# A cross-attention and routed-expert layer on one core: order of the opening work and of the work around the expert table

**Profile.** The page is one execution under the profiler, slowest core; times in us unless marked ns, Lnnn a source line. Parts: engine busy times, 40 slices in busy tenths (PEclk is TensorE's granted clock), DMA queues, the critical chain, the costliest instruction groups (busy, mean ns, idle before and its releaser), DMA issues.

```text
span 345.7 us, 8798 instructions
## 1 busy us (share of the span) xinstructions
PE 330.5 (96%) x2320; PEld 295.6 (86%) x2321; DVE 255.2 (74%) x774; ACT 198.2 (57%) x512; POOL 172.1 (50%) x310
## 2 busy tenths in 40 slices
PE   5889999999999999999999999999897999999995
PEld 5778899998998999989989999988785888888784
DVE  2686877878889888888798787974584676666445
ACT  3354755867759658677586674576314555455320
POOL 7322042375665755756557524336730666666550
PEclk9999999999999999999999999999999999999998
DMA  6990614517347165173361551400422332232194
GB/s 194 303 304 10 189 38 159 183 70 237 105 134 227 42 201 170 66 235 94 142 215 54 174 150 57 113 0 23 147 78 54 86 94 83 85 91 63 47 326 160
DMA packets 45612, 44.98 MB, mean 130 GB/s; under 512 B 3088, under 2 KB 40096, under 8 KB 45584
## 3 DMA queue, kind: packets, MB, share of 16 engines
q1 hardware_dynamic: 43312, 39.97, 37.7%
q0 software_dynamic: 2272, 4.67, 4.1%
HBM read 36.87 MB, written 7.76 MB: 129 GB/s over the span
## 4 chain that ended last, share of the span: by engine, by line
PE 83%; DVE 5%; issue 3%; POOL 2%; DMA 2%; ACT 2%; SPq 1%; DVEq 0%; POOLq 0%; ACTq 0%
PE ps_o L1172 25%; PE ps_s L1136 23%; PE ps_s L1419 5%; PE ps_s L1391 3%; PE ps_s L1393 3%; PE ps_s L1392 3%; PE ps_s L1406 2%; PE ps_o L1186 2%; PE ps_q L1216 2%; PE ps_q L1149 2%; PE ps_q L1127 2%; PE ps_s L1222 2%; PE ps_s L1224 2%; PE ps_s L1223 2%; DVE probs_t_all L786 2%
## 5 line engine op out<-in xcount | busy, mean ns | idle before, releaser
L1172 PE MATMUL ps_o<-ctx_rows_all,probs_t_all 128*128 128x129 f32 (+1 forms) x832 | 100.3, 274 | 0.0
L1172 PEld LDWEIGHTS ps_o<-ctx_rows_all,probs_t_all 128*128 128x128 f32 (+1 forms) x832 | 98.1, 191 | 1.7
L1136 PE MATMUL ps_s<-q_t,ctx_raw 128*128 128x256 f32 x384 | 95.2, 380 | 1.2 <-ACT q_t L548 0.9
L1136 PEld LDWEIGHTS ps_s<-q_t,ctx_raw 128*128 128x128 f32 x384 | 68.3, 190 | 8.4 <-issue 1.5
L571 ACT ACTIVATE probs_t_all<-probs_t_all 128x512 f32<-128x512 f32 x96 | 59.2, 623 | 2.9 <-DVE probs_t_all L786 2.9
L786 DVE TENSOR_TENSOR probs_t_all<-ps_s,less_max 128x512 f32<-128x512 f32 x96 | 58.7, 677 | 0.0
L528 POOL DMA_INDIRECT token_y<-y_sorted,numbers x39 | 37.7, 967 | 33.8 <-DVE y_sorted L1070 18.3
L482 POOL DMA_INDIRECT sorted_x<-xs,row_new x32 | 32.8, 1026 | 40.1 <-DVE row_new L855 34.3
L756 DVE TENSOR_TENSOR tops<-ps_s,tops 128x512 f32<-128x512 f32 x64 | 43.9, 685 | 3.5 <-PE ps_s L1136 0.8
L582 ACT ACTIVATE spread_max<-ident,neg_max 128x128 fp32r<-128x128 f32 x32 | 11.1, 394 | 34.4 <-DVE neg_max L776 34.4
L718 ACT ACTIVATE ctx_raw<-ps_s 128x256 f32<-128x256 f32 x39 | 14.9, 383 | 27.2 <-PE ps_s L1393 27.2
(11 more groups left out here) (170 smaller groups left out, 648.4 us busy)
## 6 DMA issues: line engine op xcount, KB each, us to landing
ctx_raw<-ctx_t SPq DMA_DIRECT2D x16, 800.5 KB, 6.3
ctx_rows_all<-ctx_n SPq DMA_DIRECT2D x16, 768.0 KB
x_sorted<-sorted_x SPq DMA_DIRECT2D x39, 64.5 KB
w_raw<-expert_gu SPq DMA_DIRECT2D x8, 256.0 KB, 4.4
probs_t_all<-token_y SPq DMA_DIRECT2D x4, 512.0 KB, 5.9
out<-X SPq DMA_DIRECT2D x7, 256.0 KB, 3.0
X<-x SPq DMA_DIRECT2D x1, 1536.0 KB, 9.5
token_y<-y_sorted,numbers POOLq DMA_INDIRECT x39, 2.2
```

The source lines that it names most:

```text
L1136: last = pe.matmul(ps_s[:, c * T * 128:(c + 1) * T * 128], ctx_raw[par][:, c * 128:(c + 1) * 128], q_t[par][:, :], start=True, stop=True)
L1172: last = pe.matmul(ps_o[:, t * A:(t + 1) * A], probs_t[par][0:n, c, t, :], ctx_rows[par][0:n, c, :], start=(c == 0), stop=(c == KC - 1))
```

**Old kernel.**

| | us |
|---|---|
| median of three runs | 349.21 |
| profiled execution | 347.5 |
| its span | 345.7 |
| TensorE busy | 330.5 (96%) |
| VectorE busy | 255.2 (74%) |
| first scores on TensorE start | 10.69 |
| scores of the second batch start | 22.43 |
| TensorE idle between 256.0 and 262.4 | 2.45 |
| one `down` of a group (16 instructions) | 1.78 |
| first product of the expert tiles starts | 262.36 |
| TensorE behind the expert tiles starts | 324.29 |
| last addition starts | 342.03 |

**Task.**

```python
# x [16,256,128], ctx [16,1601,128], 8 experts, 256 hidden columns
x = x + tanh(g_xattn) * (softmax(q(layernorm(x)) @ k(ctx).T / sqrt(128)) @ v(ctx) @ Wo.T + bo)
h = layernorm(x)                          # second norm
logits = h @ router_w.T; top = max(logits); e = argmax(logits)
moe = expert[e](h * sigmoid(top))         # silu(gate) * up, then down, of one expert for each token
shared = (silu(h @ Sg) * (h @ Su)) @ Sd   # of every token
out = x + tanh(g_ffn) * (moe + shared)
```

**Change tried.** At the begin, `number_rows` (the empty rows) goes behind the first two norms' factors on GpSimd; ScalarE keeps the first query ahead of norming batch 1; VectorE takes the statistics of batch 1 ahead of the folded weights and those of batch 2 at the end of its first step; batch 2 is normed in ScalarE's second step instead of its first.

Later, VectorE ends the expert table ahead of the second half of group 2 and of the shared additions; `gate` and `up` of group 4 go ahead of the expert tiles, in TensorE's work between the table and the tiles, and its `down` behind them; the `down` of group 3 goes behind the first two turns of sorted tiles; `gate` of group 5 takes the place of that of group 4 at the end of the tiles.

```diff
 # GpSimd
+                if type(b) is int and b == 1:
+                    add_bias(2)
-                if has(2):
+                if has(2) and not starting(b):
                     add_bias(b + 2)
-            number_rows()
             reciprocal_std(0, 0)
             reciprocal_std(1, 1)
+            number_rows()
 # ScalarE
                     keep_tops(b)
+                if type(b) is int and b == 1:
+                    normalize(2, 0)
...
-                if has(2):
+                if has(2) and not starting(b):
                     normalize(b + 2, par)
...
-            normalize(1, 1)
             act.wait_ge(S["fold_ready"], 2)
             keep_query(0, 0)
+            normalize(1, 1)
...
-            for g in range(3, FIRST):
+            for g in range(3, FIRST + 1):
                 wide_silu(g, 0)
                 wide_silu(g, 1)
 # VectorE
-                if starting(b):
-                    dve.wait_ge(S["ld_x_next"], 16)
-                    statistics(2, 0)
                 if has(0):
                     more_tops(b, 1)
...
                     choose(b - 3, 1 - par)
+                if starting(b):
+                    dve.wait_ge(S["ld_x_next"], 16)
+                    statistics(2, 0)
...
+            statistics(1, 1)
             dve.wait_ge(S["fold_done"], 1)
...
-            statistics(1, 1)
             dve.wait_ge(S["gates_ready"], 1)
...
             wide_hidden(2, 0)
             find_experts()
+            sum_before()
+            find_tiles()
             wide_hidden(2, 1)
             add_shared(1)
-            sum_before()
-            wide_hidden(3, 0)
-            find_tiles()
-            wide_hidden(3, 1)
-            add_shared(2)
-            for g in range(4, FIRST):
+            for g in range(3, FIRST + 1):
                 wide_hidden(g, 0)
-                add_shared(g - 1)
                 wide_hidden(g, 1)
-            add_shared(FIRST - 1)
...
             for m in range(2):
                 stage_sorted(m, m, m)
+            for g in range(2, FIRST):
+                add_shared(g)
 # TensorE
+            gate(2, 0)
             turn_xn2(B - 1, 1)
-            gate(2, 0)
+            up(2, 0)
             logits(B - 1)
-            up(2, 0)
             gate(2, 1)
...
             down(1)
-            for g in range(3, FIRST):
-                gate(g, 0)
-                up(g, 0)
-                gate(g, 1)
-                up(g, 1)
-                down(g - 1)
-            down(FIRST - 1)
+            gate(3, 0)
+            gate(3, 1)
+            up(3, 0)
+            gate(FIRST, 0)
+            gate(FIRST, 1)
+            up(3, 1)
+            down(2)
+            up(FIRST, 0)
+            up(FIRST, 1)
...
-                    gate(FIRST, 0)
+                    gate(FIRST + 1, 0)
...
-                    gate(FIRST, 1)
+                    gate(FIRST + 1, 1)
...
+                    if type(m) is int and m == 2:
+                        wait(pe, "wide_added", FIRST)
...
                 turn_sorted(m, m, 0)
-            pe.wait_ge(S["wide_added"], FIRST)
+            down(FIRST - 1)
+            pe.wait_ge(S["wide_hid"], FC * (FIRST + 1))
             over_items(pe, NJ, item)
...
-            up(FIRST, 0)
-            up(FIRST, 1)
-            for g in range(FIRST + 1, GROUPS):
+            down(FIRST)
+            up(FIRST + 1, 0)
+            up(FIRST + 1, 1)
+            for g in range(FIRST + 2, GROUPS):
                 gate(g, 0)
```

More of the change, by code:

```diff
@@ L48, in flamingo_layer @@
     DEPTH = 4
-    assert FIRST >= 4 and GROUPS - FIRST >= 2 and G * 128 == BANK and G == 2 * T and NJ > 3 * DEPTH
+    assert FIRST == 4 and GROUPS - FIRST >= 3 and G * 128 == BANK and G == 2 * T and NJ > 3 * DEPTH
     assert (E - 1) * REGION < 256
@@ L726, in _ @@
             over_items(act, NJ, item)
-            for g in range(FIRST, GROUPS):
+            for g in range(FIRST + 1, GROUPS):
                 wide_silu(g, 0)
@@ L1079, in add_experts @@
                 dve.tensor_tensor(rows, rows, y_token[:, G * i:G * (i + 1), :], ALU.add).then_inc(S["out_ready"], 1)
-            wide_hidden(FIRST, 0)
-            wide_hidden(FIRST, 1)
             for g in range(FIRST + 1, GROUPS - 1):
```

**Forecast.** TensorE was taken to bound the kernel nearly everywhere, the change acting where it does not. 349.2 less 1.0 at the begin, less 2.0 around the table, and 0.3 for slips, gave 346.5 us, range 344.8 to 348.5.

**Outcome.** New time over old: 0.9959, so close to no change.

The changed kernel took 347.05 us, the median of 14 executions (345.89 to 348.02), against 348.55 us for the kernel before in 14 executions on the same chips (347.62 to 349.37). The ratio is 0.9959, with a 95% interval of 0.9944 to 0.9975: about 1.4 us faster, half of the 2.7 us that were forecast.

What follows compares the result with a forecast made beforehand.

Steps and rivals of the forecast that it cites:

- The part around the expert table: Around the table: group 4's four products fill TensorE's idle time, 2.8 us less behind the experts, 0.8 given back, net about 2.0.
- the begin: At the kernel's start: earlier first scores and batch 2's statistics off VectorE's path to the first maximum, 1.0 us gained.
- The query ahead of the norming: At the begin: no wait behind batch 1's norming (0.88 us), first norm about 0.4 us earlier; scores about 1.2 us earlier.
- An earlier table buys nothing by itself: Around the table: the first sorted load waits for the stores of empty rows, landing at 258.7, so an earlier table gains nothing.
- The start of the experts: Behind the table: first expert product at 263.2 instead of 262.36 us, 0.8 us given back.
- The stall of the second gate: Ahead of the experts: group 4's second gate stalls about 1.5 us, as group 2's second half stands behind the table.
- The chain at the end: At the end: returned rows and last additions shift with the experts' end but had slack against TensorE.
- The chances: For the whole kernel: faster 0.67, within half a per cent 0.25, slower 0.08.

**Why half of the forecast gain came.**

**The main cause.** The part around the expert table gained 0.9 us instead of the 2.0 us forecast, and the begin at most the 0.9 us that it gains when TensorE is at full pace there, instead of 1.0. Around the table, four products moved ahead of the experts make the end 2.3 us shorter instead of 2.8, in the mean of three traces against five, and 1.4 us instead of 0.8 are given back because the experts start later. That leaves 0.9 us net, and 0.5 us when the fall of TensorE's clock in two of the five is taken out; how much of the time won comes from the moved products and how much from the clock is open, as said below. Run by themselves, the begin took 347.96 us (ratio 0.9984, 0.9966 to 1.0001) and the table with the experts 347.90 us (0.9973, 0.9958 to 0.9988); the product of the two ratios is 0.9957, that of the whole change 0.9959.

**The query ahead of the norming: right, with a condition that was missed.** The forecast had the scores 1.2 us earlier, 0.4 of it by an earlier first norm, and 1.0 us of that lasting. With the begin alone changed the norm started 0.24 us earlier (6.40 against 6.64 us), the scores 0.90 us earlier (9.79 against 10.69 us) and the tokens were counted 0.92 us earlier (249.16 against 250.08 us). But the durations were taken from one trace in which TensorE was at full pace by then. In the profiled execution of the whole change, eight filler products (whose result is not used) took 1.06 instead of 0.61 us and the query 1.16 instead of 0.67 us, and the scores started at 10.71 us. With the table part alone changed, TensorE was as slow, and the scores of the old begin started at 11.22 us: at that pace the new begin gained 0.51 us there and 0.34 us by the count of the tokens. With six more filler products at the start the changed kernel ran them in 0.61 and 0.67 us, and took 346.44 us (ratio 0.9933, 0.9911 to 0.9954).

**An earlier table buys nothing by itself: held.** The table was done at 255.71 instead of 257.05 us, and the first sorted tile's load was issued at 258.95 against 258.93 us.

**The start of the experts: mis-sized.** Forecast was 0.8 us later (263.2 instead of 262.36 us). The stall of the second gate was right: 1.5 us forecast, 1.62 measured. The experts started at 263.72 us, 1.36 us later; measured from the count of the tokens the delay was 1.4 us in the mean of three traces against five. With all of group 4 and the down of group 3 ahead of the experts, the chain there runs through VectorE and TensorE instead of the stores of the empty rows.

**The chain at the end, said to have slack against TensorE: this step failed.** The forecast let the end shrink by the full 2.8 us of TensorE's work that left it. TensorE's last product did come earlier, 0.53 us by the two traces although the experts ended 2.3 us later there. But from it to the last addition it took 1.39 us instead of 0.58. The returned rows come later, so GpSimd's additions (until 338.99 us instead of 336.35) now overlap VectorE's, and one of VectorE's took 1491 ns instead of 690. It ended 0.55 us behind GpSimd's last. With the table part alone one such addition of VectorE's took 1759 ns, in the changed kernel with more filler 1279 ns, and in the five traces of the old order, where GpSimd is through before, none took over 694 ns. That is 0.6 to 1.1 us more for one addition in each trace of the new order. The Trainium skill (SBUF — State Buffer, SBUF: two separate sides) says of such a pair, both with two inputs in SBUF, that the one that starts second blocks until the first is through. The traces agree: with the table part alone GpSimd's last addition began 0.05 us behind one of VectorE's and took 1750 instead of about 1285 ns, and VectorE's next ended 0.56 us behind it.

**The chances.** Faster by over half a per cent was given 0.67; 0.41% was measured, inside the range and below that bound. The forecast summed gains at full size and took off 0.3 us for everything that takes away from them. That the time fell inside the range is owed to a range 3.7 us wide; the net around the table was forecast at more than twice what it was.

**A rival that stands: the clock.** TensorE idles ahead of the experts in the order of before, and in two of that order's five traces the granted clock then fell to 0.50 at the first tiles, which cost 1.05 and 1.04 us. The change would then gain by keeping TensorE busy. The record of all executions speaks for it. Those two have a mean granted clock of 0.992 and 0.995, the six other profiled ones 0.997 or more. By that mark the clock fell in 40 of 52 executions of the kernel before, in 2 of 12 with the table part alone, and in 1 of 14 with the whole change. Without a fall the kernel before took 347.95 us and the table part alone 347.90 us on the same chip; with one, the kernel before took 349.20 us. Against it speaks the run with unused products in that idle time and nothing moved: the clock fell in 2 of its 12 executions, and it took 349.04 us all the same, ratio 1.0005 (0.9983 to 1.0027); and with the begin alone changed, executions with a fall took 347.97 us and the two without one 347.82 us. Whether the unused products cost elsewhere what the clock gave back is not shown. So the gain of the table part is shown, but not what carries it. Open too is why the stage of the experts varies by 1.5 us from trace to trace, and how often TensorE is at half pace at the begin: it was in two of eight traces, one of each order of the begin.

**What to carry to other kernels.**

Work moved from behind a stage into an idle time ahead of it pays what the end gets shorter less what the stage starts later; read both, and then ask which engine ends the kernel once TensorE is through earlier. Where several parts of a change are worth under 1 us each and executions differ by 2 us, run the parts alone, and compare stretches over all traces at hand, and the granted clock of all executions, rather than one trace with another: what looks like the worth of a moved instruction can be a clock that falls less often. A term read from a stretch in which an engine was still coming up to speed needs its worth at the other pace too.

**What the runs showed of the hardware that was not expected.**

About the same idle time had no fixed effect on the clock. Ahead of the experts TensorE idled 1.04, 0.29 and 0.53 us around two transposes with the begin alone changed, and the granted clock then fell to 0.50; in the kernel before, with about the same gaps (1.15, 0.23 and 0.59 us), it stayed at 1.00:

```profile
260.80:262.30 1.50, 0.66 (x2) 0.28 (x2) 0.35 (x2) 0.55 (x2) 0.00 (x0) 1.00 0.51 113
262.30:264.00 1.70, 1.64 (x7) 1.11 (x7) 0.58 (x3) 0.55 (x2) 0.00 (x0) 1.00 0.00 0
264.00:266.00 2.00, 1.86 (x12) 1.40 (x12) 1.23 (x6) 1.21 (x4) 0.00 (x0) 1.00 0.27 66
```

At the begin the clock column does not show the pace. Busy time in a stretch of the kernel after, where eight filler products took 1.06 us:

```profile
7.00:9.00 2.00, 1.48 (x11) 1.44 (x12) 0.34 (x2) 0.76 (x2) 1.79 (x4) 1.00 0.79 273
9.00:11.00 2.00, 2.00 (x12) 1.53 (x12) 0.00 (x0) 0.91 (x3) 1.19 (x4) 1.00 1.01 372
```

The column reads 1.00 there as in the trace of before, where the same products took 0.61 us. The trace holds no record of the clock so early: the first one, of full clock, begins at 10.95 us in the kernel after and at 5.67 us in the kernel before, and for a stretch ahead of it the view prints 1.00. Ahead of the first record the pace is to be read from the durations of like products.

An addition of VectorE's with both inputs in SBUF took 1491 instead of 690 ns when GpSimd was at one of the same kind, and one of GpSimd's took 1750 instead of about 1285 ns when it began 0.05 us behind VectorE's.
